# Gathers over plain runs of 128 edges, compute over pairs of run and destination block

**Profile.** One profiled execution on the slowest core, in us unless ns is written; L12 is line 12 of the kernel. 1 busy time (PEld: TensorE's weight loads), 2 busy tenths in 40 slices (PEclk: granted clock), 3 DMA queues, 4 the chain that ended last, 5 costly groups with the idle time before them and its releaser, 6 DMA issues. The chain is left out here.

```text
span 10252.9 us, 122096 instructions
## 1 busy us (share of the span) xinstructions
PE 4954.3 (48%) x24689; PEld 4090.0 (40%) x24689; DVE 5062.2 (49%) x19289; ACT 1255.5 (12%) x5182; POOL 7153.0 (70%) x7373
## 2 busy tenths in 40 slices
PE   4444444443733333333327777777774333333332
PEld 3333333333533333333227677777763222222221
DVE  3666666665455555555465444445443333333334
ACT  1111111110100000000012222222221000000000
POOL 4777777775277777777537777777764777777772
PEclk8555555555655555555569999999996555555555
DMA  3222222225122222222622222222252111222126
GB/s 106 54 54 54 54 54 54 54 54 43 52 53 53 53 53 53 53 53 53 53 57 63 62 62 62 63 63 63 63 52 70 52 52 52 52 52 52 52 51 68
DMA packets 381854, 583.44 MB, mean 57 GB/s; under 512 B 123234, under 2 KB 258019, under 8 KB 381688
## 3 DMA queue, kind: packets, MB, share of 16 engines
q0 software_dynamic: 234400, 490.12, 23.7%
q1 hardware_dynamic: 125872, 79.69, 2.7%
q10 hardware_dynamic: 21555, 13.32, 0.4%
HBM read 550.54 MB, written 32.99 MB: 57 GB/s over the span
## 5 line engine op out<-in xcount | busy, mean ns | idle before, releaser
L630 POOL DMA_INDIRECT rows<-table_rows,index x3616 | 3470.7, 960 | 1150.5 <-issue 907.2
L651 DVE TENSOR_TENSOR acc<-acc,out 128x129 f32 (+2 forms) x5424 | 1529.6, 282 | 1425.6 <-PE out L1721 1016.3
L630 POOL DMA_INDIRECT rows<-x,index x1808 | 1818.8, 1006 | 581.1 <-issue 461.1
L630 POOL DMA_INDIRECT rows<-table,index x1808 | 1716.8, 950 | 590.1 <-issue 444.7
L724 PE MATMUL out<-rows,S 128*128 128x129 f32 x3616 | 943.5, 442 | 1378.2 <-DVE S L762 1378.2
L1135 PE MATMUL out<-rows,S 128*64 128x129 f32 x3616 | 895.2, 429 | 1466.6 <-DVE S L1180 1466.6
L1721 PE MATMUL out<-rows,S 128*32 128x128 f32 x3616 | 855.6, 418 | 1450.4 <-DMA rows<-table_rows,index 1443.9
L724 PEld LDWEIGHTS out<-rows,S 128*128 128x128 f32 x3616 | 809.7, 329 | 1511.9 <-DVE S L762 986.8
L1135 PEld LDWEIGHTS out<-rows,S 128*64 128x64 f32 x3616 | 713.8, 223 | 1648.0 <-DVE S L1180 1174.1
L1721 PEld LDWEIGHTS out<-rows,S 128*32 128x32 f32 x3616 | 560.4, 167 | 1745.4 <-issue 1240.2
L1429 PE MATMUL per_base<-S,rows 128*128 128x256 f32 x3616 | 944.0, 407 | 549.3 <-issue 250.7
(11 more groups left out here) (262 smaller groups left out, 3943.5 us busy)
## 6 DMA issues: line engine op xcount, KB each, us to landing
rows<-table_rows,index POOLq DMA_INDIRECT x3616
types<-types_tiled SPq DMA_DIRECT2D x453, 64.0 KB
rows<-table,index POOLq DMA_INDIRECT x1808
rows<-x,index POOLq DMA_INDIRECT x1808
x<-x_all SPq DMA_DIRECT2D x14, 448.0 KB, 3.0
table<-acc ACTq DMA_DIRECT2D x7, 462.0 KB, 3.9
table_rows<-table ACTq DMA_DIRECT2D x7, 462.0 KB
acc<-xpad SPq DMA_DIRECT2D x7, 448.0 KB, 3.7
```

What stands on the lines that cost most here:

```text
L630: pool.indirect_dma_start(out=rows[:, slot, :], out_offset=None, in_=table[:, :], in_offset=bass.IndirectOffsetOnAxis(ap=sh.index[:, slot: ...
L651: ins = v.tensor_tensor(to, to, out[0:rows, (q - 1) % 2, u, 0:width], ALU.add)
```

**Starting point.**

- median of 3 runs: 10279.64 us (10256.55 to 10288.47)
- the profiled execution: its span, first to last instruction (its time is given no other way): 10252.9 us
- PE busy: 4954.3 us (48%)
- DVE busy: 5062.2 us (49%)
- ACT busy: 1255.5 us (12%)
- POOL busy: 7153.0 us (70%), 7373 instructions
- DMA moved: 583.44 MB, mean 57 GB/s

**Reference program.**

```python
# layer 0: three attention heads, with messages m = MLP(h) of the source
a_k   = exp(relu(concat(h[src], h[dst]) @ W_att_k + b_att_k))      # k = 1, 2, 3
att_k = segment_sum(a_k, dst);  avg_a = mean over k of a_k / att_k[dst]
h_neigh = segment_sum(avg_a * m[src], dst) / max(deg, 1)
# layer 1: softmax attention
scores = leaky_relu(a_src[src] + a_dst[dst], 0.2);  attn = exp(scores - max(scores))
agg = segment_sum(h[src] * (attn / (segment_sum(attn, dst) + 1e-6)[dst])[:, None], dst)
# layer 2: 32 relations, made of 8 bases
agg = segment_sum(h[src] * norm, etype * n_nodes + dst)
node_repr = einsum("rnd,rdf->nf", agg, einsum("rb,bdf->rdf", w_comp, weight))
# layer 3: convolution with edge weights, then batch norm
out = segment_sum((x @ W)[src] * norm[:, None], dst)
# after each layer: x = layernorm(x + layer(x))
```

**Patch.** The edges are cut into 1612 plain runs of 128, whatever their destinations, and each pass gathers each run once, into a ring of 32 slots. Compute goes over pairs of a run and a window that the run touches: 1808 pairs, in 452 groups of four as before. Edges of a run outside the pair's window get no column in the one-hot matrix. A pair finds its rows by a slot number that the engine loads into registers from SBUF, with the number of gather groups it needs. SyncE paces: it waits until pairs have used a slot group, releases it to Pool, and reports landed gathers. Pool's gathers are unrolled and read their indices from the resident table, so ACT stages none. In the first two passes the destination's term comes from PE: a matmul of a transposed one-hot matrix (made on DVE from rows that ACT's queue broadcasts) with the window's terms, plus one of the identity with the source's terms; the second pass does this like the first, with one term. In the relation pass ACT copies the four gathered tiles of a group to a fixed place before PE reads them, and issues the loads of the types. The build phase is written anew: one packed gather of a run's four fields per 128 pairs, and the source indices laid out without a gather; its matmuls for the node rows are kept.

```diff
@@ -38,14 +38,19 @@
 NPAD = NODE_TILES * P
 WINDOWS = NPAD // WIN
 GRP = 4
-RING = 4 * GRP
-TILES = -(-((E + (P - 1) * WINDOWS) // P) // RING) * RING
-GROUPS = TILES // GRP
-CHUNKS = -(-TILES // P)
+TILES = -(-E // P)
+GATHERS = TILES // GRP
+RING_GROUPS = 8
+RING = RING_GROUPS * GRP
+PAIRS = -(-(TILES + WINDOWS - 1) // GRP) * GRP
+GROUPS = PAIRS // GRP
...
-                    pool.indirect_dma_start(
-                        out=to, out_offset=None, in_=field.rearrange("(a b) -> a b", b=1),
-                        in_offset=bass.IndirectOffsetOnAxis(ap=off_c[:, b:b + 1], axis=0),
-                    ).then_inc(fetched[b][k], 16)
...
+            pool.wait_ge(padded, 160)
+            for k in range(CHUNKS):
+                pool.indirect_dma_start(
+                    out=raw[:, k].rearrange("p a b -> p (a b)"), out_offset=None,
+                    in_=packed.rearrange("t k e -> t (k e)"),
+                    in_offset=bass.IndirectOffsetOnAxis(ap=tile_off[:, k:k + 1], axis=0),
+                ).then_inc(sh.fetched[k], 16)
...
-def gather_rows(pool, table, rows, index_ready, granted, sh, n, q):
-
-    pool.wait_ge(index_ready, n + 1)
-    pool.sem_inc(granted, 1)
-    for u in range(GRP):
-        slot = GRP * q + u
-        pool.indirect_dma_start(
-            out=rows[:, slot, :], out_offset=None, in_=table[:, :],
-            in_offset=bass.IndirectOffsetOnAxis(ap=sh.index[:, slot:slot + 1], axis=0),
-        ).then_inc(sh.gathered[q], 16)
...
+class Windows:
...
+    def load(self, i, j):
+        self.v.load(self.regs, self.sh.win_all[0:1, bass.ds(fours(i, j) * (4 * GRP), 4 * GRP)])
...
+class Slots:
...
+    def load(self, i, j):
+
+        block = fours(i, j)
+        if self.ahead and not (i is None and j == 0):
+            for kept, reg in zip(self.kept, self.regs[-GRP:]):
+                self.eng.reg_mov(kept, reg)
+        self.eng.load(self.regs, self.sh.slot_all[0:1, bass.ds(block * (4 * GRP), 4 * GRP)])
+        self.eng.load(self.needs, self.sh.need_all[0:1, bass.ds(block * 4, 4)])
...
+    def wait(self, rows_ready, j):
+        self.eng.wait_ge(rows_ready, self.needs[j % 4])
...
+def gather_rows(pool, sh, layer, table, rows, slot_free):
+
+
+    for g in range(GATHERS):
+        if g >= RING_GROUPS:
+            pool.wait_ge(slot_free, g - RING_GROUPS + 1)
+        for u in range(GRP):
+            t = GRP * g + u
+            pool.indirect_dma_start(
+                out=rows[:, t % RING, :], out_offset=None, in_=table[:, :],
+                in_offset=bass.IndirectOffsetOnAxis(ap=sh.src_all[:, t:t + 1], axis=0),
+            ).then_inc(sh.gathered[g % RING_GROUPS], 16)
...
+def pace_gathers(sp, sh, layer, used, slot_free, rows_ready):
+
+
+    regs = [sp.alloc_register(f"free{layer}_{k}") for k in range(8)]
+    for g in range(GATHERS + 1):
+        if RING_GROUPS <= g < GATHERS:
+            at = g - RING_GROUPS
+            if at % 8 == 0:
+                sp.load(regs, sh.free_all[0:1, at:at + 8])
+            sp.wait_ge(used, regs[at % 8])
+            sp.sem_inc(slot_free, 1)
+        if g > 0:
+            sp.wait_ge(sh.gathered[(g - 1) % RING_GROUPS], gathered_count(layer, g - 1))
+            sp.sem_inc(rows_ready, 1)
+
...
-def stage_indices(act, sh, index_ready, summed, n, q):
-
-    at_least(act, summed, n - 3)
-    act.copy(sh.index[:, GRP * q:GRP * q + GRP],
-             sh.src_all[:, bass.ds(n * GRP, GRP)]).then_inc(index_ready, 1)
+class RelRows:
...
+    def load(self, act, sh, hot_ok, n, j):
+
+        at_least(act, hot_ok, n - 3)
+        pairs = sh.rel_rows[bass.ds(n * GRP, GRP), :].rearrange("(a t) e -> a (t e)", a=1)
+        act.dma_start(self.rows[:, j % 4, :], pairs.to_broadcast([WIN, GRP * P])).then_inc(self.landed[j % 4], 16)
...
-            def step(i, q):
-                n = i * 4 + q
+            slots = Slots(pe, sh, "l0", ahead=True)
+            windows = Windows(pe, sh, "l0pe")
+
+            def terms(i, j):
+
+                n, b = group(i, j), j % 2
+                if j % 4 == 0:
+                    slots.load(i, j)
+                    windows.load(i, j)
+                pe.wait_ge(hotT_ok, n + 1)
+                at_least(pe, relu_ok, n - 1)
+                slots.wait(rows_ready, j)
+                for u, (slot, window) in enumerate(zip(slots.of(j), windows.of(j))):
+                    to = zps[:, b, 3 * u:3 * u + 3]
+                    pe.matmul(to, hotT[:, b, P * u:P * u + P], window_slice(sh.picks0, window, 3),
+                              start=u == 0, stop=False)
+                    mm = pe.matmul(to, sh.ident[:], flat[:, bass.ds(slot * TROW + (D + 1), 3)],
+                                   start=False, stop=u == GRP - 1)
...
+            @each_group(pe)
+            def _(i, j):
+                terms(i, j + 1)
+                n, b = group(i, j), j % 2
                 pe.wait_ge(s_ready, n + 1)
                 at_least(pe, added[GRP - 1], n - 1)
-                for u in range(GRP):
-                    mm = pe.matmul(out[:, q % 2, u, 0:AROW],
...
+                    mm = pe.matmul(out[:, b, u, 0:AROW], S[:, b, u].rearrange("p k d -> p (k d)"),
+                                   flat[:, bass.ds(slot * TROW, AROW)], start=True, stop=True)
                 mm.then_inc(summed, 1)
-
...
+            def turned_hot(i, j):
+
+                n, b = group(i, j), j % 2
+                two_ago = plus(v, n, -1)
+                v.wait_ge(rel.landed[j % 4], fours(i, j) * 16 + 16)
+                ins = v.tensor_scalar(hotT[:, b, :], rel.rows[:, j % 4, :], sh.lane[0:WIN, 0:1], None,
+                                      op0=ALU.is_equal)
+                on(ins, z_mm, two_ago).then_inc(hotT_ok, 1)
...
-                on(v.tensor_reduce(dst_term[:], picked[:], axis=AX.X, op=ALU.add),
-                   picked_ok, now).then_inc(term_ok, 1)
-                v.wait_ge(sh.gathered[q], gathered_count(0, i))
-                on(v.tensor_tensor(z[:, b], dst_term[:], rows[:, GRP * q:GRP * q + GRP, D + 1:D + 4],
-                                   ALU.add), term_ok, now).then_inc(z_ready, 1)
...
+            def take_rows(i, j):
+
+                n, b = group(i, j), j % 2
+                if j % 4 == 0:
+                    slots.load(i, j)
+                slots.wait(rows_ready, j)
+                at_least(act, based, n - 1)
+                for u, slot in enumerate(slots.of(j)):
+                    ins = act.copy(still[:, b, u, :], flat[:, bass.ds(slot * D, D)])
+                ins.then_inc(taken, 1)
...
                 for u in range(GRP):
-                    mm = pe.matmul(per_base[:, b, u, :], rows[:, GRP * q + u, :],
+                    mm = pe.matmul(per_base[:, b, u, :], still[:, b, u, :],
                                    S[:, b, u].rearrange("p k d -> p (k d)"), start=True, stop=True)
...
+            def _(i, j):
+                n, b = group(i, j), j % 2
+                if j % 4 == 0:
+                    slots.load(i, j)
                 pe.wait_ge(s_ready, n + 1)
                 at_least(pe, added[GRP - 1], n - 1)
-                pe.wait_ge(sh.gathered[q], gathered_count(3, i))
-                for u in range(GRP):
-                    mm = pe.matmul(out[0:WIN, q % 2, u, 0:D], S[:, q % 2, u, :],
-                                   rows[:, GRP * q + u, :], start=True, stop=True)
+                slots.wait(rows_ready, j)
+                for u, slot in enumerate(slots.of(j)):
+                    mm = pe.matmul(out[0:WIN, b, u, 0:D], S[:, b, u, :], flat[:, bass.ds(slot * D, D)],
+                                   start=True, stop=True)
                 mm.then_inc(summed, 1)
-
```

More of the change, by code:

```diff
@@ L230, in build_tiles_and_tables @@
[L230 to L249, removed]
@@ L250, in build_tiles_and_tables @@
-        win_t = ctx.enter_context(nc.sbuf_tensor("win_t", [CHUNKS, P], U8))
+            if len(shape) == 4:
+                view = view.rearrange("p (a b c) -> p a b c", b=shape[2], c=shape[3])
+            return view
+        edge_rows = carve("acc", [P, 4, ROW], I32)
+        less = carve("acc", [P, ROW])
+        homes["acc"][1] = 0
+        raw = carve("acc", [P, CHUNKS, 4, P], I32)
+        homes["acc"][1] = 5 * ROW
+        x_all = carve("acc", [P, NODE_TILES, D])
+        xT = [carve("acc", [P, BN]) for _ in range(2)]
@@ new lines, in build_tiles_and_tables @@
+        partial, bound = carve("scratch", [P, 4]), carve("scratch", [P, 4])
+        edge_i, tile_i = carve("scratch", [P, 2, 2], I32), carve("scratch", [P, 2, 2], I32)
+        span, some = carve("scratch", [P, 2, 2]), carve("scratch", [P, 2])
+        npair, first, end = carve("scratch", [P, 2]), carve("scratch", [P, 2]), carve("scratch", [P, 2])
+        win_id, per_win = carve("scratch", [P, 2]), carve("scratch", [P, 2, 4], BF16)
+        got = carve("scratch", [P, CHUNKS, 3])
+        pair_col, off_f = carve("scratch", [P, CHUNKS]), carve("scratch", [P, CHUNKS])
@@ L439, in _ @@
-            turn_chunk(BATCHES, 0)
+            rest_of(2)
```

(304 more changed lines are left out.)

825 lines of the change are left out of this document (412 added, 413 removed).

**Effect.** Run time went up by 16.7%.

The changed kernel takes 11979.65 us (median; 11979.38 to 11984.51) where the kernel before takes 10270.08 us: 1.1668 times the time, 95% interval 1.165 to 1.1685, or 1710 us more. The profiled execution took 11984.51 us and spans 11982.8 us.

What follows compares the result with a forecast made beforehand. It took Pool's issue of gathers to bound the edge passes. Savings of 100 us in each of the first two passes, 250 in convolution, 130 in relations and 50 in the build sum to 630 us: 9650 us, range 9250 to 10800.

Steps and rivals of the forecast that it cites:

- the gathers set the pace before: Four edge passes: Pool's issue of indirect gathers sets the pace, 1.278 us each, 1.327 us in the third layer's pass.
- 1011 us off: Four edge passes: 1612 gathers instead of 1808 per pass, if gathers still end last everywhere, giving 9270 us.
- 31 us a turn at 1.2 GHz: PE, first two passes: 8.4 us of register loads plus 4 x 5.7 us of matmuls per turn of four groups.
- 3.5 us had been forecast: Register loads: 16 cost some 3.5 us, estimated from DVE's stalls for 4 and 12 window registers.
- The slower case: First two passes: PE's clock stays low, loads stall it fully, 2825 us each, about 10880 us; chance of slower overall 0.33.
- Convolution was forecast at 250 us saved: Convolution pass: only slot loads added on PE, so it should stay bound by gathers, 250 us saved.
- Relations was forecast at 130: Relation pass: PE at 75% busy, new loads and copies on ACT, 130 us saved.
- The build phase was forecast at 50: Building the tables: 15 large fetches instead of 75 save perhaps 50 us, by estimate.

**Why the prediction was wrong.**

The main cause of the outcome: the change put eight small fp32 matmuls (the term matmuls) per group of four pairs on PE in the two attention passes. At 1.2 GHz they take 4.12 us a group beside the 2.07 us of the summing matmuls, and together with 5.69 us of register loads per turn of four groups they make PE the pacer, at 29.9 us a turn, where the gathers need about 18. With one small matmul in place of the eight and all register loads kept, the kernel took 9304.22 us, 2675 us less than the changed kernel and 0.9065 of the kernel before.

- That the gathers set the pace before, and that 1612 of them in place of 1808 per pass would take 1011 us off if they still ended last everywhere, for 9270 us: right for the attention passes and the convolution. With one term matmul per group the attention passes took 2051 and 2044 us, where 1612 gathers at 1.278 us make 2060 us. That this kernel's 9304.22 us lies so near 9270 us is partly luck: its relation pass saved 84 us where the sum counts 260 (196 x 1.327), and the build phase and the other passes saved more than the sum has for them.
- That PE in these passes would have 8.4 us of loads a turn and 5.7 us of matmuls a group, 31 us a turn at 1.2 GHz: right within 4%, 29.9 us were measured, though by two errors of opposite sign: the matmuls took 6.06 us instead of 5.7, and PE's gap at the register loads was 5.69 us instead of 8.4. Taking the 16 window registers out shortened the gap by 4.1 us, where 3.5 us had been forecast, and the whole kernel by 938 us.
- The slower case that the prediction named, a low clock with loads that stall, was the right mechanism, but it was priced at a halfway 25 us a turn (10880 us) though the text's own sum for that clock was 31 us. At 31 us two passes of 3500 us would have given about 12240 us, 2% above the 11979.65 us measured; the range ended at 10800 us.
- Convolution was forecast at 250 us saved, and saved 270: there PE only gained slot loads, and gathers still pace. Relations was forecast at 130 and saved 84; Pool shows 1643.1 us busy and 636.4 us idle for its 1612 gathers there, of which 475.7 us are its own issue and the other 160.7 us waits for SyncE's release of slots. So that pass stays near the gathers' pace, but not at it. The build phase was forecast at 50 and saved 39.

By the Trainium skill (TensorE: Matmul & The Clock Gate, Part 1, "What's actually happening") the default state of PE's clock is throttled and activity releases it. In the attention passes the trace doesn't agree as far as busy time is the activity: 94% busy stayed at 0.50. By the Trainium skill (Runtime: NRT & Kernel Launch, "Instruction fetch mechanics") the runtime's own register loads, which come from HBM, cost some 200 ns per register. The loads here come from SBUF and cost 4.1 us for 16, or 0.25 us each, so the size is alike.

**What to carry to other kernels.**

When work moves from an engine with slack to PE, price it at the clock that the same stage shows now, and let the higher clock be the hopeful case; a busy share taken from another stage does not buy its clock. Count small matmuls by the instruction: a 3-column fp32 matmul with its weight load took as long here (0.515 us for its two instructions) as a 129-column one (2.07 us for four of them). And loads of registers from SBUF stand on the engine's own time (4.1 us for 16 on PE, when they were left out), so the number per turn belongs in the sum of each engine that makes them.

**What the runs showed of the hardware.**

- PE's granted clock stayed at 0.50 through whole passes with PE busy 81%, and 94% when the gaps were cut, while another pass of the same run with 81% had 0.94.
- At the clock of 0.50 a matmul of the 32 x 128 transposed one-hot that moves 3 columns takes 0.515 us in its two fp32 instructions, about as long as a summing one, of 128 x 128, that moves 129 (four start 2.00 us before the next matmul).
- Making the identity matmuls move 128 columns raised three of the four in a group from 0.515 to 0.73 us at 0.50, though the summing matmuls move 129 in about 0.5 us each. Why these differ was not tried.
- In that kernel the clock rose to 1.00 in thirteen short stretches of the first pass. There the 3-column matmul took 0.31 us for 0.515 and a group 3.80 us for 6.68, but PE's gap for the same register loads was 7.14 us for 5.28, so the turn gained less than its matmuls did.
